# Decoder layer with experts: q and k replicated through DRAM, zeros in the lead-in's waits, places redrawn

### What does this kernel compute?

```python
# x: (32, 128, 128), ctx_1024: (32, 77, 128); 16 heads of 8 channels, float32
x = _layernorm(x + attn(x))           # linear attention: gelu(q)+0.21, gelu(k)+0.21, rope,
                                      # out = q_r @ (k_r^T v) / (q . mean(k)); own norm with gamma, beta
x = _layernorm(x + xattn(x, ctx))     # softmax(Q K^T / sqrt(8)) V, 16 heads, then Wo
def body(acc, expert):                # experts: top 4 of 16 by router, weights c
    w1e, b1e, w2e, b2e, ce = expert
    hmid = gelu(x @ w1e + b1e)
    return (acc + (hmid @ w2e + b2e) * ce[:, None], None)
out, _ = lax.scan(body, zeros_like(x), (w1, b1, w2, b2, c.T))
x = _layernorm(x + out)
```

### Which lines change?

The parts of k and q are written to DRAM (k_parts, q_parts) and read back into the replicas, with 3 reads each. The products of the last two experts get PSUM banks of their own, and the last sum, its moments and its norm go by halves of two sequences. TensorE multiplies zeros into an unused bank: 17 products before the first weights arrive, and given numbers of them ahead of steps of the two lead-in bodies. Their counts are in PE_FILL0 and PE_FILL1; fill is called before q, kv01, kv23, k_mean, kv, den, out, v1, x1_t, k, q_x, max_t, wo, x2_t, the first scores and the first transposed scores, and not before values and u_t. The load of the first-layer weights moves behind place 7 of the first body, the context's load behind the biases, and conversions of the weights to other places. All tables of places are redrawn; of these only the head of one is shown.

```diff
-SPREAD = 16 * (2 * 3 * BLK + 2)
+SPREAD = 16 * (2 * 3 + 2)
...
-PE_AT = dict(x_t=3, q=10, kv01=12, kv23=17, k_mean=22, kv=28, den=29, out=36, cx_t=43, v1=47, x1_t=54, k=52,
-             q_x=63, scores=(8, 8, 9, 10, 10, 12, 13, 14), max_t=19, scores_t=(24, 30, 38, 40), values=(37, 40,
...
+PE_AT = dict(x_t=1, q=4, kv01=6, kv23=13, k_mean=29, kv=32, den=33, out=36, cx_t=43, v1=46, x1_t=58, k=54,
+             q_x=63, scores=(8, 8, 12, 12, 16, 17, 20, 23), max_t=25, scores_t=(31, 33, 38, 40), values=(37, 39,
...
+FILL_START = 17
+PE_FILL0 = dict(q=2, kv01=12, kv23=0, k_mean=0, kv=0, den=0, out=2, v1=0, k=10, x1_t=50, q_x=1)
+PE_FILL1 = dict(q=8, kv01=5, kv23=0, scores=0, max_t=1, scores_t=4, kv=11, den=0, out=0, k_mean=7, values=0,
+                wo=3, q_x=1, x2_t=0, v1=0, x1_t=15, u_t=43)
+
+HIGH_W = (28, 67, 73, 77, 77, 85)
+LOW_W = (33, 67, 90, 91, 116, 126)
+SCALE_W = (49, 105)
+LOAD_W = (25, 26, 45, 74)
...
+W1_W = (7,)
...
+        idle = sb("idle", [P, T], F16)
...
+        def second_bank(f, e, b=0):
+
+            if isinstance(f, int) and f == GROUPS - 1 and e >= E - 2:
+                return bB if e == E - 2 else (bC, bD)[b // 2]
+            return bY
...
-        def replicate(eng, a, to, parts, low_set, high, low, blocks):
-
-            for n in (0, 3 - low_set, low_set):
-                since(eng, low if n == low_set else high, a + 1)
-                for i in blocks:
-                    eng.dma_start(to[n::SETS, i, :], parts[32 * i:32 * (i + 1), int(n == low_set), :]).then_inc(s["ld_rep"], 16)
+        k_parts = nc.dram_tensor("k_parts", (P, 2, B * CTX), F16, kind="Internal").ap()
+        q_parts = nc.dram_tensor("q_parts", (P, 2, T), F16, kind="Internal").ap()
...
+            def stage_k(a):
+
+                since(sp, "ld_rep", SPREAD * a)
+                since(sp, "kxh", a + 1)
+                since(sp, "kxl", a + 1)
+                sp.dma_start(k_parts, kx[:, :, :]).then_inc(s["st_k"], 16)
+
             def spread_k(a):
 
                 since(sp, "t_p", B * a)
-                replicate(sp, a, k_rep, kx, 1, "kxh", "kxl", range(BLK))
+                since(sp, "st_k", 16 * (a + 1))
+                by_block = k_parts.rearrange("(i r) t n -> r i t n", i=BLK)
+                for n in (0, 2, 1):
+                    sp.dma_start(k_rep[n::SETS, :, :], by_block[:, :, int(n == 1), :]).then_inc(s["ld_rep"], 16)
+
+            def stage_q(a):
+
+                since(sp, "ld_rep", SPREAD * a)
+                since(sp, "qxh", a + 1)
+                sp.dma_start(q_parts[:, 0, :], qx[:, 0, :]).then_inc(s["st_qh"], 16)
+                since(sp, "qxl", a + 1)
+                sp.dma_start(q_parts[:, 1, :], qx[:, 1, :]).then_inc(s["st_ql"], 16)
 
             def spread_q(a):
 
-                zero(a)
-                replicate(sp, a, q_rep, qx, 2, "qxh", "qxl", range(BLK))
+                stage_q(a)
+                by_block = q_parts.rearrange("(i r) t n -> r i t n", i=BLK)
+                since(sp, "st_qh", 16 * (a + 1))
+                for n in (0, 1):
+                    sp.dma_start(q_rep[n::SETS, :, :], by_block[:, :, 0, :]).then_inc(s["ld_rep"], 16)
+                since(sp, "st_ql", 16 * (a + 1))
+                sp.dma_start(q_rep[2::SETS, :, :], by_block[:, :, 1, :]).then_inc(s["ld_rep"], 16)
...
-            load_cx(0)
             for to, n in ((bq, "L0_attn_bq"), (xbq, "L0_xattn_bq"), (xbk, "L0_xattn_bk")):
                 sp.dma_start(to[:, :], A[n].rearrange("(n a) -> n a", a=1)).then_inc(s["ld_b"], 16)
             for i, n in enumerate(("L0_attn_bk", "L0_attn_bv", "L0_attn_gamma", "L0_attn_beta")):
                 sp.dma_start(wide[:, i, :], row(n).broadcast_to([P, P])).then_inc(s["ld_wide"], 16)
+            load_cx(0)
             swap(0)
             sp.wait_ge(s["i_rows"], 6)
             zero(0)
+            stage_k(0)
             spread_k(0)
             load_x(1)
             load_cx(1)
-            replicate(sp, 0, q_rep, qx, 2, "qxh", "qxl", (0, 1))
+            spread_q(0)
...
+            stage_k(1)
             spread_k(1)
+            zero(1)
...
+            for half in range(2):
+                two = slice(2 * half, 2 * half + 2)
+                since(sp, "end_fin", half + 1)
+                sp.dma_start(out_dram[GROUPS - 1][:, two, :], fin[:, two, :]).then_inc(s["st_out"], 16)
...
+            since(pool, "fin", GROUPS - 1)
+            for half in range(2):
+                two = slice(2 * half, 2 * half + 2)
+                since(pool, "end_ve", half + 1)
+                pool.tensor_tensor(rstd[:, 3, two], ve[:, 3, two], half_pow[:, two], ALU.pow).then_inc(s["end_rs"], 1)
...
-            act.dma_start(w_stage[:, :].rearrange("p (e n) -> p e n", e=E),
-                          A["L0_ffn_w1"].rearrange("e c n -> c e n")).then_inc(s["ld_w1"], 16)
...
+                if p == W1_W[0]:
+                    act.dma_start(w_stage[:, :].rearrange("p (e n) -> p e n", e=E),
+                                  A["L0_ffn_w1"].rearrange("e c n -> c e n")).then_inc(s["ld_w1"], 16)
...
-                    since(act, "ld_rep", SPREAD * a)
+                    since(act, "st_k", 16 * a)
...
+                    since(act, "st_qh", 16 * a)
                     act.activation(qx[:, 0, :], bC, ACT.Identity, bias=xbq[:, :]).then_inc(s["qxh"], 1)
-                    if first_group(a):
-
-                        act.wait_ge(s["i_rows"], 6)
-                        replicate(act, a, q_rep, qx, 2, "qxh", "qxl", (2, 3))
...
+            filler = {}
+
+            def fill(step):
+
+                for _ in range(filler.get(step, 0)):
+                    pe.matmul(bH[:, 0, :], idle[:, 0:P], idle[:, :], start=True, stop=True)
+
+            pe.wait_ge(s["i_idle"], 1)
+            for _ in range(FILL_START):
+                pe.matmul(bH[:, 0, :], idle[:, 0:P], idle[:, :], start=True, stop=True)
...
                 if p == at["x1_t"]:
+                    fill("x1_t")
                     since(pe, "x1", a + 1)
...
-                since(pe, "comb", n)
+                if second_bank(f, e) is bY:
+                    since(pe, "comb", n)
                 for b in range(B):
-                    o, tok = bY[:, b * P:(b + 1) * P], slice(b * P, (b + 1) * P)
+                    o, tok = second_bank(f, e, b)[:, b * P:(b + 1) * P], slice(b * P, (b + 1) * P)
...
+                    if n == E * GROUPS - 1 and b == 1:
+                        m.then_inc(s["y_half"], 1)
...
+                filler.clear()
+                if f is None:
+                    filler.update(PE_FILL0 if g is None else PE_FILL1)
...
+            dve.memset(idle[:, :], 0.0).then_inc(s["i_idle"], 1)
...
-                    m = dve.scalar_tensor_tensor(out=(acc_all if e == E - 1 else acc)[:, b, :], in0=bY[:, b * P:(b + 1) * P],
+                    m = dve.scalar_tensor_tensor(out=(acc_all if e == E - 1 else acc)[:, b, :], in0=second_bank(f, e)[:, b * P:(b + 1) * P],
...
+            def last_half(half):
+
+                f, e, two = GROUPS - 1, E - 1, (2 * half, 2 * half + 1)
+                if half == 0:
+                    dve.wait_ge(s["y_half"], 1)
+                    since(dve, "comb", E * f + e)
+                    since(dve, "acc_b2", f + 1)
+                    since(dve, "fin", f)
+                else:
+                    since(dve, "y_p", E * f + e + 1)
+                for b in two:
+                    m = dve.scalar_tensor_tensor(out=acc_all[:, b, :], in0=second_bank(f, e, b)[:, b * P:(b + 1) * P],
+                                                 scalar=cw[:, b, e:e + 1], in1=acc[:, b, :], op0=ALU.mult, op1=ALU.add)
+                m.then_inc(s["end_sum"], 1)
+                since(dve, "end_sum", half + 1)
+                for b in two:
+                    m = dve.bn_stats(stats[:, 3, b, :], acc_all[:, b, :])
+                m.then_inc(s["end_st"], 1)
+                static_wait()
+                since(dve, "end_st", half + 1)
+                for b in two:
+                    m = dve.bn_aggr(mv[:, 3, b, :], stats[:, 3, b, :])
+                m.then_inc(s["end_ag"], 1)
+                since(dve, "end_ag", half + 1)
+                dve.tensor_scalar(ve[:, 3, 2 * half:2 * half + 2], mv[:, 3, 2 * half:2 * half + 2, 1], 1e-5, None, ALU.add).then_inc(s["end_ve"], 1)
+
+            def last_fin(half):
+                since(dve, "end_rs", half + 1)
+                since(dve, "st_out", 16 * (GROUPS - 1))
+                for b in (2 * half, 2 * half + 1):
+                    m = dve.tensor_scalar(fin[:, b, :], acc_all[:, b, :], mv[:, 3, b, 0:1], rstd[:, 3, b:b + 1], ALU.subtract, ALU.mult)
+                m.then_inc(s["end_fin"], 1)
...
-            for e in range(E - LAG, E):
+            for e in range(E - LAG, E - 1):
                 combine(GROUPS - 1, e)
-            sum_moments(GROUPS - 1)
-            finish(GROUPS - 1)
+            last_half(0)
+            last_half(1)
+            last_fin(0)
+            last_fin(1)
```

(94 more changed lines are left out.)

### Where does the old version spend its time?

The page is one execution under the profiler, slowest core; times in us unless marked ns, Lnnn a source line. Parts: engine busy times, 40 slices in busy tenths (PEclk is TensorE's granted clock), DMA queues, the critical chain, the costliest instruction groups (busy, mean ns, idle before and its releaser), DMA issues. The chain is left out here.

```text
span 648.6 us, 16382 instructions
## 1 busy us (share of the span) xinstructions
PE 575.1 (89%) x6364; PEld 424.0 (65%) x6364; DVE 423.5 (65%) x1470; ACT 407.3 (63%) x521; POOL 239.7 (37%) x165
## 2 busy tenths in 40 slices
PE   2725958999899999999999989999999989999993
PEld 1512734777667776778677867777677856676762
DVE  1555287764785778767885879587867775366354
ACT  2611636697558855886568665966488648956660
POOL 5460331434226432354236231733254322342421
PEclk9955577999999999999999999999999999999998
DMA  7422010000100020002100110011000110000000
GB/s 189 133 75 71 3 43 26 20 27 3 38 22 3 4 65 20 21 2 55 30 21 1 50 38 20 2 40 37 12 20 3 33 26 6 2 17 2 1 17 17
DMA packets 30372, 19.67 MB, mean 30 GB/s; under 512 B 4648, under 2 KB 28984, under 8 KB 30296
## 3 DMA queue, kind: packets, MB, share of 16 engines
q1 hardware_dynamic: 22664, 13.20, 7.6%
q10 hardware_dynamic: 7280, 5.01, 2.5%
q0 software_dynamic: 352, 0.43, 0.4%
HBM read 8.87 MB, written 2.10 MB: 17 GB/s over the span
## 5 line engine op out<-in xcount | busy, mean ns | idle before, releaser
L487 POOL TENSOR_TENSOR gl<-g,gh 128x1024 f16<-128x1024 f32 x64 | 136.3, 2130 | 270.1 <-ACT gh L655 270.1
L666 ACT ACTIVATE g<-ps,b 128x512 f32<-128x512 f32 x256 | 168.5, 686 | 88.1 <-PE ps L927 86.9
L1278 DVE SCALAR_TENSOR_TENSOR acc<-ps,cw,acc 128x128 f32<-128x128 f32 x448 | 126.0, 344 | 112.7 <-PE ps L949 57.6
L949 PEld LDWEIGHTS ps<-w,g 128*128 128x128 f32 x1024 | 120.3, 192 | 13.0 <-issue 10.5
L949 PE MATMUL ps<-w,g 128*128 128x128 f32 x1024 | 127.1, 277 | 1.4 <-DVE acc L1278 1.3
L925 PE MATMUL ps<-x2h,w1h 128*128 128x512 f16 x256 | 98.0, 383 | 2.9 <-ACT g L666 2.7
L926 PE MATMUL ps<-x2l,w1h 128*128 128x512 f16 x256 | 97.4, 380 | 0.0
L927 PE MATMUL ps<-x2h,w1l 128*128 128x512 f16 x256 | 97.3, 380 | 0.0
L945 PE MATMUL ps<-w2h,gh 128*128 128x128 f16 x512 | 89.3, 220 | 2.5 <-DVE acc L1278 2.1
L947 PE MATMUL ps<-w2h,gl 128*128 128x128 f16 x512 | 89.0, 219 | 0.0
L946 PE MATMUL ps<-w2l,gh 128*128 128x128 f16 x512 | 89.0, 219 | 0.0
(11 more groups left out here) (177 smaller groups left out, 857.9 us busy)
## 6 DMA issues: line engine op xcount, KB each, us to landing
q_rep<-qx SPq DMA_DIRECT2D x90, 32.0 KB
x<-in_x SPq DMA_DIRECT2D x8, 256.0 KB, 3.1
w_stage<-in_L_ffn_w ACTq DMA_DIRECT2D x1, 2048.0 KB, 19.0
q_swap<-q SPq DMA_DIRECT2D x16, 128.0 KB, 2.1
out<-fin SPq DMA_DIRECT2D x8, 256.0 KB, 2.4
k_rep<-kx SPq DMA_DIRECT2D x96, 19.2 KB
cx<-in_ctx SPq DMA_DIRECT2D x8, 154.0 KB
w<-in_L_ffn_w ACTq DMA_DIRECT2D x2, 512.0 KB, 8.8
```

Of the source, the lines that this page charges most:

```text
L487: pool.tensor_tensor(gl[:, j % SPLIT_RING, :, :], g32[:, e % RING, :, :], gh[:, j % SPLIT_RING, :, :], ALU.subtract).then_inc(s["lo"], 1)
L666: act.activation(g32[:, e % RING, h, :], bH[:, h, :], ACT.Gelu, bias=b1[:, e, h:h + 1], scale=1.0 / WS).then_inc(s["gelu"], 1)
L949: m = pe.matmul(o, g32[:, e % RING, h, tok], w2[:, j, h, :], start=(h == 0), stop=(h == HALF - 1))
L1278: m = dve.scalar_tensor_tensor(out=(acc_all if e == E - 1 else acc)[:, b, :], in0=bY[:, b * P:(b + 1) * P], scalar=cw[:, b, e:e + 1], in1= ...
```

### What were the times without the change?

| | before |
|---|---|
| time, median of 3 runs | 652.55 us (647.39 to 654.58) |
| profiled execution, its own time | 651.37 us |
| its span in the trace | 648.6 us |
| mean granted TensorE clock | 0.948 |
| TensorE busy (PE) | 575.1 us, 89% |
| VectorE, ScalarE, GpSimd busy | 65%, 63%, 37% |
| first 144 us: PE busy | 95.5 us |
| 580 to 649 us: PE busy | 56.0 us |

### Faster or slower?

The edit saved 2.6% of the run time.

The changed kernel takes 634.06 us (median; 632.64 to 635.53), the kernel before 649.97 us in the same comparison: the ratio is 0.9736, 95% interval 0.969 to 0.978. The profiled execution took 632.64 us, its span is 630.6 us, the mean granted clock 0.981 (0.948 before).

The account below looks back on a forecast made before the run. The prediction took TensorE to bound most of the kernel, with only some 1.6% left there from 320 to 520 us. Lead-in 12, steady part 5 and end 2 us sum to 19 us, giving 633.5 us, between 616 and 650.

Parts of the forecast that it names:

- The first term: Lead-in: zeros in TensorE's waits keep the clock full, and weights loaded later free DMA engines; 12 us.
- The step of the forecast: Steady part: five copies instead of twelve shorten q's path by 3 or 4 us; scores wait about 1 us a group; 5 us.
- The lead-in's step: Lead-in, 40 to 80 us: zeros fill TensorE's waits; at full clock work falls by about 8 us, plus 2 or 3.
- all zeros fitted into the waits: Lead-in: the longest fill, 50 products, takes about 11 us at full clock, matching the 11.4 us wait for x1.
- The term for the later loads: Lead-in: weights loaded later leave the first loads more of the DMA engines; 2 us.
- The redrawn places in the steady part: Redrawn places, named without a stretch: they could add or cost a few us, outside the 19 us sum.
- The end: End: 9.57 us of second products, sums and moments go by halves and without the shared bank; 2 us.
- the wrong half of its own sentence: End: the sentence named both work by halves and no shared bank, for 2 us together.
- The danger named: Lead-in: if the clock isn't granted, about 150 products take 66 us against 48 us idle; time about 668 us.

Follow-up runs that it names:

- another with the same lead-in: Changed kernel with the end of before (one bank, one sum over four sequences, one store): 638.19 us, ratio 0.980.

### Why was the prediction right, and where it was wrong?

The forecast was 633.5 us, the kernel took 634.06 (649.97 before, ratio 0.974). That the two agree to 0.6 us is in part luck. The forecast took 19 us off 652.55 us; the gain was 15.9 us, off 649.97. Lead-in, steady part and end were to give 12, 5 and 2 us; the traces have 6.1, 8.2 and 3.7, in two executions that lie 1.4 us above and below their medians, so that the lead-in's share is nearer 4 us (an estimate from the medians). The first term was about twice what came, or more; the others were too small.

**The main cause** is the replication of k and q through DRAM. One queue had to issue 24 copies a group, at some 0.6 us each, and TensorE waited for the replica of q once in each body: 7.1 us over the seven bodies with experts. With 3 stores and 6 reads in their place the wait is 0.2 us, and from the start of q's first part to the issue of its last copy it is 4.4 us instead of 8.7. Put alone into the kernel before, this part shortened the later six of the seven bodies from 410.3 to 403.2 us, and the kernel to 643.67 us (ratio 0.991, 0.986 to 0.996). Taken alone out of the changed kernel it cost all of the gain: 649.17 us, with 9.1 us of these waits. The step of the forecast, one wait of about 1 us a group that a shorter path takes away, was right, and so was its size for these six bodies: 5 us forecast, 5.1 in the changed kernel (410.3 to 405.2). The other 3.1 us came in the first body with experts (72.2 to 69.1), which the forecast left out; neither the copies alone (72.7) nor the places without them (73.6) gave that, it took both. What was missed besides is how far the new places depend on the copies: with the old copies the same places lose 13 us in the bodies. The Trainium skill, in "Perfetto Trace Analysis", section "What 'DMA-bound' means", lists the issuing engine's sequencer, solid with issues, as a limit of its own besides the transfers; this trace agrees: 12 issues in a row took 7.5 to 8.0 us while the queue's packets used 7.6% of the engines' time over the span.

**The lead-in's step was wrong.** It said that zeros in TensorE's waits keep the clock full, and that work at half clock therefore halves: 10 us from the zeros, 2 from later loads. The clock did rise, to 0.94 and 0.89 in the two stretches read (0.50 before; 0.59 and 0.60 in the changed kernel without zeros). But without any zeros the kernel took 632.07 us, and its lead-in ended at 92.4 us; with them it ended at 92.2 us in one traced execution and at 89.0 us in another with the same lead-in. The step that failed is the one from a full clock to less time. In the first body TensorE waits for a chain through VectorE, ScalarE and GpSimd: from the mean of k to the transposes of x1 it took 20.1 us with zeros and without. And zeros ahead of early steps hold that chain up: 12 of them took 4.1 us ahead of the first products of k and v, and the first part of q came 4.4 us later, partly as the context landed 1.8 us later too. What the second body won at the higher clock (4.6 us) only paid that back. In the other execution with zeros q's delay was 1.3 us, and the lead-in ended 3.4 us sooner than without. So the traces give the zeros nothing to some 3 us, and the medians (634.06 us with, 632.07 without) show no gain. That all zeros fitted into the waits was also argued from a wait's length, 11.4 us, and not from which steps stand behind the zeros. The kernel before points the same way: three of its 19 executions in one comparison had a mean granted clock of 0.986, the others 0.944 to 0.956, and these three took 649.6 to 650.8 us, where the median of all is 650.7. The Trainium skill's "TensorE: Matmul & The Clock Gate", section "Why this matters for your kernels", advises to leave no long gaps between bursts of products; the runs agree that filled gaps keep the clock up, and show no gain in time from it here that is clear of the spread.

The term for the later loads, 2 us, isn't borne out. TensorE's first products began at 9.3 us (9.8 without zeros), no sooner than the 8.7 us of the kernel before, and the context, loaded later, now kept TensorE waiting for 4.0 us. The later loads weren't undone alone.

**What then shortened the lead-in is known in part.** TensorE stood 4.9 us for q's replica there, ahead of the scores of group 0. In the new places products of group 1 stand ahead of these scores, and the wait is 1.2 us with zeros and 0.4 without any. With the old places it stays, under the new copies alone (5.1 us) and with all else changed (5.8 us). So this wait fell to the order of TensorE's steps, and neither to the zeros, which the forecast meant to fill it, nor to the copies. For the lead-in as a whole the cause stays open: four kernels with the new places and copies had 89.0 to 92.4 us, the one with new places and old copies 95.1, three with the old places 98.3 to 108.8, but with the old places either zeros and loads were drawn for another order, or the loads were the old ones, and executions of one kernel differ by 3 us and more.

**The redrawn places in the steady part** gave nothing: with the old ones under the new copies a body took 68.17 us, with the new 68.45.

**The end** was sized at 2 us by sums and moments in halves. It gave 3.7 in the traces and 3.9 when undone. The forecast looked for it in the wrong half of its own sentence: the banks of their own took 3.1 us out of the time between the last sums, since TensorE no longer waited until VectorE had read the one bank (1.3 us ahead of the products of each of the last two experts), and the halves about 0.7.

**The danger named**, zeros at half clock that overrun their waits, to 668 us (its own figures, 18 us more than 652.55, give some 670), didn't come to pass. The longest fill, 50 zeros, took 12.5 us instead of 11, and x1 came 0.2 us after its end. With the places of before under the same zeros the lead-in took 108.8 us, but not by that danger: there the 50 zeros ended 2.4 us before x1, and TensorE waited 5.8 us for the context and 5.8 us for q's replica.

### What carries over to other kernels?

Price a row of small copies by the time its queue needs to issue them, not by their bytes; a second trip in larger pieces can be the shorter path. Before idle time is filled to keep a clock up, ask who that engine waits for: on a chain through other engines a faster clock gives little, and each filler ahead of a step of the chain is a delay of its own. When a change has parts drawn for one another, undo each part alone and add each alone, and compare stages of the trace rather than totals: here each of two parts, undone, cost nearly the whole gain, one of them most of it in the bodies, the other all of it in the lead-in. Where one stage swings from execution to execution, trace it more than once before a few us in it are explained.

### What did the runs show of the hardware?

The time of a copy's issue didn't follow its bytes here: a read of 128 KB from DRAM into four blocks of rows took the queue 0.62 us (median), a copy of 32 KB between SBUF rows 0.59 us, and a store of 128 KB to DRAM 0.33 us. The store of a part of q landed in 1.7 us (median).
